# The MLP of a one-chip layer in seven block products for eight

**Trace summary.** The page is one execution under the profiler, slowest core; times in us unless marked ns, Lnnn a source line. Parts: engine busy times, 40 slices in busy tenths (PEclk is TensorE's granted clock), DMA queues, the critical chain, the costliest instruction groups (busy, mean ns, idle before and its releaser), DMA issues.

```text
span 2680.6 us, 31728 instructions; the slowest of 8 cores (2672.6 to 2680.6 us)
## 1 busy us (share of the span) xinstructions
PE 2619.7 (98%) x13304; PEld 1220.4 (46%) x13304; DVE 698.2 (26%) x727; ACT 379.3 (14%) x399; POOL 148.8 (6%) x280
## 2 busy tenths in 40 slices
PE   5999999999999999999999999999999999999999
PEld 3544444444444444444444444444444444444454
DVE  6410244445567203202301310320230130031023
ACT  4511233311123210010010001001001001100100
POOL 0000000000000000000000000000000000000000
PEclk9999999999999999999999999999999999999999
DMA  9430232332212222122123213212212321321399
GB/s 220 112 60 1 40 64 58 71 104 40 36 29 40 43 53 44 20 48 47 24 33 58 36 24 55 40 22 50 43 20 40 56 32 28 56 40 20 63 234 300
DMA packets 64122, 161.07 MB, mean 60 GB/s; under 512 B 10089, under 2 KB 20329, under 8 KB 61426
## 3 DMA queue, kind: packets, MB, share of 16 engines
q0 software_dynamic: 41504, 95.47, 22.3%
q1 hardware_dynamic: 22482, 63.57, 7.6%
HBM read 233.46 MB, written 21.01 MB: 95 GB/s over the span
## 4 chain that ended last, share of the span: by engine, by line
PE 96%; DMA 2%; issue 1%; DVE 1%; ACT 0%; DVEq 0%; SPq 0%; ACTq 0%; POOLq 0%
PE pt_a L895 16%; PE pt_b L895 16%; PE pt_a L913 14%; PE pt_b L913 14%; PE pt_a L675 8%; PE pt_a L832 4%; PE pt_b L832 4%; PE pt_b L816 4%; PE pt_a L855 2%; PE pt_b L942 2%; PE pt_b L855 2%; PE pt_a L942 2%; PE pt_a L789 1%; DMA pool<-in_w_p 1%; DMA pool<-x 1%
## 5 line engine op out<-in xcount | busy, mean ns | idle before, releaser
L895 PE MATMUL pt_a<-bufB,pool 128*128 128x512 bf16 x2048 | 447.3, 379 | 0.0
L895 PE MATMUL pt_b<-bufB,pool 128*128 128x512 bf16 x2048 | 447.3, 379 | 0.0
L913 PE MATMUL pt_a<-pool 128*128 128x512 bf16 x1792 | 395.9, 379 | 0.0
L913 PE MATMUL pt_b<-pool 128*128 128x512 bf16 x1792 | 395.9, 379 | 0.0
L1156 DVE TENSOR_TENSOR bufA<-pt_a,bufA 128x2048 bf16<-128x2048 f32 x48 | 110.0, 2292 | 884.8 <-PE pt_a L913 884.8
L895 PEld LDWEIGHTS pt_a<-bufB,pool 128*128 128x128 bf16 x2048 | 200.6, 98 | 241.4
L895 PEld LDWEIGHTS pt_b<-bufB,pool 128*128 128x128 bf16 x2048 | 200.2, 98 | 241.9
L913 PEld LDWEIGHTS pt_b<-pool 128*128 128x128 bf16 x1792 | 175.5, 98 | 211.3
L913 PEld LDWEIGHTS pt_a<-pool 128*128 128x128 bf16 x1792 | 175.2, 98 | 211.6
L675 PE MATMUL pt_a<-bufA,pool 128*128 128x512 bf16 x1024 | 230.6, 386 | 2.8 <-DVE pool L1045 2.8
L1268 ACT ACTIVATE pool<-pt_a,b_c 128x2048 bf16<-128x2048 f32 x32 | 62.9, 1967 | 1141.2 <-PE pt_a L895 1141.2
(11 more groups left out here) (178 smaller groups left out, 1574.0 us busy)
## 6 DMA issues: line engine op xcount, KB each, us to landing
pool<-w_p POOLq DMA_DIRECT2D x64, 512.0 KB, 5.1
pool<-w_p POOLq DMA_DIRECT2D x112, 256.0 KB, 3.6
pool<-x SPq DMA_DIRECT2D x16, 1024.0 KB, 8.9
bufB<-x SPq DMA_DIRECT2D x32, 512.0 KB, 19.0
out<-bufB SPq DMA_DIRECT2D x32, 512.0 KB, 17.8
pool<-in_w_p POOLq DMA_DIRECT2D x16, 512.0 KB, 8.5
pool<-out_w_p POOLq DMA_DIRECT2D x16, 512.0 KB, 5.2
pool<-wa_p POOLq DMA_DIRECT2D x16, 256.0 KB, 6.0
```

The source lines that it names most:

```text
L895: i = e.matmul(pt[mh % 2][:, g * SEG:(g + 1) * SEG], w1sl(mh)[:, k * 128:(k + 1) * 128], B(k, g * SEG, (g + 1) * SEG), start=(k == 0), sto ...
L913: i = e.matmul(pt[m % 2][:, g * SEG:(g + 1) * SEG], w2ring(n)[:, k * 128:(k + 1) * 128], pool2[:, k * D + g * SEG:k * D + (g + 1) * SEG], ...
```

**Timings so far.**

- time, median of 2 runs (lowest to highest): 2820.74 us (2683.25 to 2958.24)
- the profiled execution's own time: 2682.5 us
- its span, slowest core (of 2672.6 to 2680.6): 2680.6 us
- TensorE busy: 2619.7 us, 98%
- VectorE busy: 698.2 us, 26%
- ScalarE busy: 379.3 us, 14%
- DMA: mean 60 GB/s; HBM read 233.46 MB, written 21.01 MB
- chain that ended last: TensorE 96%, DMA 2%, issue 1%, VectorE 1%
- granted TensorE clock, by core: 0.997 to 1.000

**Computes.**

```python
def _L0_attn_ref(x, ...):
    h = _layernorm(x, ln1_w, ln1_b) @ in_w + in_b
    y = _ssm_heads(h.reshape(B_, T_, N_HEADS, HEAD_DIM), A, Bm, Cm, Dm)
    x = x + (y @ out_w + out_b)
    m = _layernorm(x, ln2_w, ln2_b)
    m = jax.nn.gelu(m @ w1 + b1, approximate=False) @ w2 + b2
    return x + m

# _L0_ffn_ref: 8 experts of rank 128, the two of largest routing weight for each token
xn = _layernorm(x)
x = x + _L0_attn_ref(xn, ...) + _L0_ffn_ref(xn, router_w, Wa, Wb)
```

**Patch.** The MLP runs once for each of two groups of 1024 tokens, and in each over 4 chunks of 2048 hidden columns. A chunk is 8 units of w1 and 8 of w2 (`NU` = 128 in all). A unit takes a weight panel of 2 x 2 blocks and a token operand of 2 x 2 blocks (each 1024 features by 512 tokens) and makes its 2 x 2 results in seven products of eight matmuls, after Strassen's scheme in Winograd's form: products share PSUM banks, three for each unit, and a bank is read between one product and the next that adds to it. VectorE makes the four sums of weight blocks (`wsum`), the four sums of operand blocks (`t_ops`, `t4_op`) and the reads (`read`); ScalarE copies three banks of a w1 unit and applies four gelus. Weights are repacked on the host, 2 MB of float32 a unit, in three slots, and are read in both groups. The second group's X and running sum are parked in DRAM and fetched later, which makes room for slots and scratch in `bufA`'s other half (`strip`). The output is turned at the end of each group, in 64 pieces of 128 tokens by 512 features, between the products of units 58 to 65 and 122 to 127, the last eight pieces after the last unit. `b2` is added together with the experts' output.

```diff
-NHC = 8
+NHC = 4
+NU = 128
+ORD = [m for k in range(8) for m in (k, k + 8)]
...
+PRODUCTS = (
+    (0, 0, "B11"), (1, 1, "B21"), (0, 5, "T2"), (2, 4, "T1"), (0, 2, "T3"), (2, 6, "B22"),
+    (0, 3, "T4"),
+)
+def is_up(u):
+    return u % 16 < 8
+def ups_before(u):
+    return 8 * (u // 16) + min(u % 16, 8)
+def reads_before(u):
+    return 3 * ups_before(u) + 7 * (u - ups_before(u))
+def chunk_of(u):
+    return (u % 64) // 16
+def pieces_in(u):
+    for g in range(2):
+        i = u - 64 * g - 58
+        if 0 <= i < 8 and u < NU:
+            return [32 * g + 4 * i + n for n in range(4)]
+    return []
+def pair_end(n):
+    return 64 * (n // 32) + 57 + 2 * (n % 32 // 8)
...
+    def bank(u, x):
+        n = 3 * (u % 2) + x
+        return pt[n // 4][:, (n % 4) * 512:(n % 4) * 512 + 512]
+    def turned(n):
+        return pt[1][:, 1024 + (n % 2) * 512:1536 + (n % 2) * 512]
+    def strip(m):
+        return bufA[:, m * D + 1024:m * D + 2048]
+    def wblk(u, b):
+        if u % 3 == 2:
+            return strip(b)
+        c = (u % 3) * 7168 + b * 1024
         return pool1[:, c:c + 1024]
...
+    def wraw(u, half):
+        if u % 3 == 2:
+            return bass.AP(bufA, 2 * half * D + 1024, [[NT * D, 128], [D, 2], [1, 1024]])
+        c = (u % 3) * 7168 + half * 2048
+        return pool1[:, c:c + 2048].rearrange("p (a b) -> p a b", a=2)
+    def wsrc(u, half):
+        d = d_w1 if is_up(u) else d_w2
+        return d[chunk_of(u) * 8 + u % 8, :, half * 2048:half * 2048 + 2048].rearrange(
+            "p (a b) -> p a b", a=2)
+    t1f, t2f, t5f = (strip(m).bitcast(F32) for m in (8, 9, 10))
+    sumf = [strip(m).bitcast(F32) for m in (11, 12)]
...
+        e.wait_ge(s["p_p"], 7 * 56)
+        for b in range(2):
+            for m in (4 * b, 4 * b + 8):
+                e.wait_ge(s[f"xp{ORD.index(m + 3) % 4}"], 64)
+                e.dma_start(out=bass.AP(bufB, m * D, [[NT * D, 128], [D, 4], [1, 1024]]),
+                            in_=d_x1p[:, m:m + 4]).then_inc(s[f"xr{b}"], 16)
+        for n in range(32):
+            e.wait_ge(s["v_f"], n + 1)
+            e.dma_start(out=piece(d_out_t, n), in_=two(xo(n))).then_inc(s[f"qo{n % 4}"], 16)
+            if 2 <= n < 30:
+                e.wait_ge(s[f"qo{(n - 2) % 4}"], 16 * ((n - 2) // 4 + 1))
+                e.dma_start(out=two(xo(n + 2)), in_=piece(d_x_t, n + 2)).then_inc(
+                    s[f"gx{(n + 2) % 4}"], 16)
...
+        for u in range(NU):
+            if u == 0:
                 e.wait_ge(s["p_st"], 4)
...
+                e.wait_ge(s["v_mb"], 4)
+            elif u == 2:
+                e.wait_ge(s["rp0"], 32)
+                e.wait_ge(s["rp2"], 32)
+            elif u >= 3:
+                e.wait_ge(s["p_p"], 7 * (u - 2))
+            for half in range(2):
+                e.dma_start(out=wraw(u, half), in_=wsrc(u, half)).then_inc(s[f"wl{u % 3}"], 16)
...
+        def turn(n):
+            if n % 8 == 0:
+                e.wait_ge(s["v_rd"], reads_before(pair_end(n) + 1))
+            if n >= 2:
+                e.wait_ge(s["v_f"], n - 1)
+            p0, t = n % 32 // 8 * 2, n % 8
+            for j, m in enumerate((p0, p0 + 1, p0 + 8, p0 + 9)):
+                i = e.matmul(turned(n)[:, j * 128:(j + 1) * 128], A(m, t * 128, t * 128 + 128),
+                             ident_b[:, :], start=True, stop=True)
+            i.then_inc(s["p_f"], 1)
+        for u in range(NU):
+            up, p, n_up, n_rd = is_up(u), u % 8, ups_before(u), reads_before(u)
+            turns = pieces_in(u)
+            for j, (x, b, name) in enumerate(PRODUCTS):
+                if j == 0:
+                    e.wait_ge(s[f"wl{u % 3}"], 32 * (u // 3 + 1))
+                    if u == 0:
+                        e.wait_ge(s["v_e"], 31)
+                        e.wait_ge(s["a_x"], NT)
+                    elif u >= 2 and is_up(u - 2):
+                        e.wait_ge(s["a_h"], 4 * ups_before(u - 2) + 4)
+                    elif u >= 2:
+                        e.wait_ge(s["v_rd"], reads_before(u - 2) + 7)
+                    if u == 64:
+                        e.wait_ge(s["xr0"], 32)
+                        e.wait_ge(s["xr1"], 32)
+                elif j == 1:
+                    if u == 1:
+                        e.wait_ge(s["v_e"], 32)
+                    if u >= 2:
+                        e.wait_ge(s["v_rd"], reads_before(u - 2) + (1 if is_up(u - 2) else 2))
+                elif j == 2:
+                    e.wait_ge(s["v_ws"], 4 * u + 2)
+                    if up:
+                        e.wait_ge(s["a_cp"], 3 * n_up + 1)
+                    else:
+                        e.wait_ge(s["v_rd"], n_rd + 1)
+                elif j == 3:
+                    if u >= 2:
+                        e.wait_ge(s["v_rd"], reads_before(u - 2) + (3 if is_up(u - 2) else 6))
+                elif j == 4:
+                    e.wait_ge(s["v_ws"], 4 * u + 3)
+                    if up:
+                        e.wait_ge(s["a_cp"], 3 * n_up + 2)
+                    else:
+                        e.wait_ge(s["v_rd"], n_rd + 3)
+                elif j == 5:
+                    e.wait_ge(s["v_ws"], 4 * u + 4)
+                    if up:
+                        e.wait_ge(s["a_cp"], 3 * n_up + 3)
+                    else:
+                        e.wait_ge(s["v_rd"], n_rd + 4)
                 else:
...
+                    e.wait_ge(s["v_rd"], n_rd + (2 if up else 5))
+                if u == 0 and j == 2:
+                    e.wait_ge(s["v_tx"], 32)
+                if u == 64 and j == 2:
+                    e.wait_ge(s["v_tx"], 40)
+                if not up and p == 0 and j == 0:
+                    e.wait_ge(s["a_h"], 4 * n_up - 4)
+                if not up and p == 0 and j == 2:
+                    e.wait_ge(s["v_th"], 4 * n_up - 4)
                 for k in range(8):
...
+                    if not up and p == 0 and k == 7:
+                        if j == 0:
+                            e.wait_ge(s["a_h"], 4 * n_up - 3)
+                        elif j == 1:
+                            e.wait_ge(s["a_h"], 4 * n_up)
+                        elif j == 2:
+                            e.wait_ge(s["v_th"], 4 * n_up - 1)
+                        elif j == 6:
+                            e.wait_ge(s["v_th"], 4 * n_up)
+                    i = e.matmul(bank(u, x), wblk(u, b)[:, k * 128:(k + 1) * 128],
+                                 X_(name, k) if up else H_(name, k),
+                                 start=(k == 0 and j in (0, 1, 3)),
+                                 stop=(k == 7), skip_group_check=(j not in (0, 1, 3)))
+                i.then_inc(s["p_p"], 1)
+                if turns and j in (1, 2, 4, 5):
+                    turn(turns[(1, 2, 4, 5).index(j)])
+        for n in range(56, 64):
+            turn(n)
...
+        def t_ops(opnd, k, sem, n):
+            e.tensor_tensor(opnd("T1", k), opnd("B12", k), opnd("B11", k), ALU.subtract
+                            ).then_inc(s[sem], 1)
+            e.tensor_tensor(opnd("T3", k), opnd("B22", k), opnd("B12", k), ALU.subtract
+                            ).then_inc(s[sem], 1)
+            e.wait_ge(s[sem], n + 1)
+            e.tensor_tensor(opnd("T2", k), opnd("B22", k), opnd("T1", k), ALU.subtract
+                            ).then_inc(s[sem], 1)
+        def t4_op(opnd, k, sem, n):
+            e.wait_ge(s[sem], n + 3)
+            e.tensor_tensor(opnd("T4", k), opnd("B21", k), opnd("T2", k), ALU.subtract
+                            ).then_inc(s[sem], 1)
+        def wsum(u, j):
+            if u >= NU:
+                return
+            if j == 0:
+                e.wait_ge(s[f"wl{u % 3}"], 32 * (u // 3 + 1))
+                if u == 2:
+                    e.wait_ge(s["rp0"], 64)
+                    e.wait_ge(s["rp2"], 48)
+                e.tensor_tensor(wblk(u, 4), wblk(u, 2), wblk(u, 3), ALU.add).then_inc(s["v_ws"], 1)
+            elif j == 1:
+                e.wait_ge(s["v_ws"], 4 * u + 1)
+                e.tensor_tensor(wblk(u, 5), wblk(u, 4), wblk(u, 0), ALU.subtract
+                                ).then_inc(s["v_ws"], 1)
+            elif j == 2:
+                e.tensor_tensor(wblk(u, 2), wblk(u, 0), wblk(u, 2), ALU.subtract
+                                ).then_inc(s["v_ws"], 1)
+            else:
+                e.wait_ge(s["v_ws"], 4 * u + 2)
+                e.tensor_tensor(wblk(u, 6), wblk(u, 1), wblk(u, 5), ALU.subtract
+                                ).then_inc(s["v_ws"], 1)
+        for i in range(3):
+            norm2(i)
+        for i in range(NT):
+            m = ORD[i]
+            if i + 3 < NT:
+                norm2(i + 3)
+            if i % 2:
+                k = i // 2
+                e.wait_ge(s["a_x"], i + 1)
+                for q in (i - 1, i):
+                    e.wait_ge(s[f"xp{q % 4}"], 16 * (q // 4 + 1))
+                t_ops(X_, k, "v_tx", 4 * k)
+                t4_op(X_, k, "v_tx", 4 * k)
+            if i == 14:
+                for j in range(4):
```

(235 more changed lines are left out.)

140 lines of the change are left out of this document (25 added, 115 removed), and 3 rows, old and new, of the table SEMS.

**Outcome.** Run time went down by 6.1%.

| | before | after |
|---|---|---|
| time, median of all runs (lowest to highest) | 2734.87 us (2681.77 to 3141.24), 10 runs | 2521.63 us (2516.99 to 2833.24), 11 runs |
| ratio after to before | | 0.9388, 95% interval 0.9376 to 0.9400 |
| span of the profiled execution, slowest core | 2680.6 us | 2516.2 us |
| TensorE busy, matmuls | 2619.7 us, 13304 | 2418.3 us, 12280 |
| VectorE busy | 698.2 us | 1313.9 us |

The change makes the kernel 6.1% faster. Both medians, and the 2820.74 us of the table before, contain executions in which the cores of one die ran slower; the ratio leaves those out, and by it the time is 2517 us against 2681 to 2682 us.

What follows compares the result with a forecast made beforehand. TensorE was taken to bound the MLP: 2682.5 us before, minus 221 for the matmuls removed, plus 8 for stalls and 8 for the last pieces, gave 2478 us, predicted between 2455 and 2545 us.

Steps and rivals of the forecast that it cites:

- main term: In the MLP, 1024 matmuls of 512 columns go, all on TensorE's path: 1024 x 0.2159 = 221 us saved.
- the tail: At the end, the last eight pieces are turned and stored with no products left to hide them: 8 us.
- the turning matmuls: In the MLP, the 256 matmuls that turn the output stay, so they add no saving.
- The matmul's price: In the MLP, a TensorE matmul of 512 columns takes 0.2159 us, from 32 in 6.91 us.
- VectorE's work fits beside a unit's matmuls: In a w2 unit, VectorE's reads and sums take 7.4 us of 12.1 us, 10.2 us with four finishing adds.
- The doubled weight traffic lands in time: MLP weights, read twice, 2 MB of source a unit, land in about 8 us with about 14 us allowed.
- The strongest rival: MLP weight loads: eight cores' doubled traffic halves load rate, 16 us a unit, about 2980 us; slower by over 2%, 0.07.
- Stalls of 8 us: A few stalls in the MLP where the second group's operands are formed (four sums of 2048 columns, twice): 8 us.

**Why the prediction was right in its main term and wrong in its stalls.**

The main cause of the measured outcome is the number of matmuls: 1024 of 8192 products of 512 columns went, at 0.2159 us each, 221 us, on an engine that had no gap. With one product a unit put back and nothing else changed, the kernel took 1.0148 times the time of the kernel before, 204 us more than with seven products. The prediction was 2478 us, between 2455 and 2545 us; the time by the ratio is 2517 us (median of all runs 2521.63 us). It reckoned from the 2682.5 us of the profiled execution, not from the median of 2820.74 us then in hand, and so forecast a fall of 205 us; the fall was 164 us. Of the 41 us between them 30 are stalls inside the MLP that were put at 8 us and measured 38, and 13.7 are a later start that had no term; the tail and the turning matmuls gave 2 and 1.5 us back.

- **The matmul's price, right.** 0.2159 us in both kernels, with eight in a row in one bank and a hand-over after each eight. The Trainium skill, "TensorE: Matmul & The Clock Gate", section "Wait — 56ns, not 53.3ns?", states 215.7 ns for 512 columns once warm; both traces agree.
- **VectorE's work fits beside a unit's matmuls, right.** 0.691 us a read of 512 columns and 0.69 us a weight sum of 1024 (0.65 was estimated); busy 279 of 500 us in the steady stretch, with TensorE busy 500 of 500.
- **The doubled weight traffic lands in time, right.** Two loads of 1 MB of source landed in about 7.2 us each (8 us for both was reckoned, 14 allowed). The strongest rival had loads at half their rate, 16 us a unit and 2980 us in all, more than twice what was measured. What the weight loads do to other transfers beside them was not weighed.
- **Stalls of 8 us, wrong in size: 38 us.** This is the step that failed. The prediction counted VectorE's work where the second group's operands are formed, and that four finishing adds a unit fit in 10.2 us of 12.1. It did not count what an add waits for. The first group's pieces of x pass through four slots, and a load was issued only behind the add two pieces before it. A trip of load, add and issue took 9.2 us for two pieces, 4.6 us a piece, while four were asked for in each unit of 13.0 us, one every 3.2 us. The adds waited 39 us for x; as they stand in VectorE's in-order stream ahead of the reads on which TensorE depends, TensorE lost 22.5 us of them and about 12 us more in clock (granted 0.86 to 0.91). Without the reload of x the kernel took 2483 us, with VectorE busy 51.7 of 60 us and TensorE without a wait at that place.
- **The front, left out: 13.7 us.** The weights of the first unit were issued last in GpSimd's queue, behind the experts' weights, and landed 11.4 us late for VectorE; with them issued earlier, the kernel took 2508 us. A second wait, 7.1 us, came from four norms ahead of VectorE's first reads.
- **The tail, 8 us: 6.1 us.** Right.

How much of a trip is bare latency and how much is traffic is settled only in part. With the reload's bytes sent to a scratch that nobody waits for, 23 of the 34 us came back, now as waits for stores that landed in 10.5 us instead of 3.7. With loads issued a piece further ahead the kernel took 2508 us: the landing of a store came into the trip, and a piece still took 4.2 us. With that, the first unit's weights early and the same bytes asked for more slowly, three pieces to a unit, it took 2487 us, and TensorE's waits at the change of group fell from 22.5 to 8.6 us. So the wait is one of pace, trips against requests, and how long a trip takes goes with what else is in flight: the loads of x issued beside a unit's weight loads took 8.6 to 11.3 us, the others 4.2 to 5.4. How much each gives was not separated.

**What to carry to other kernels.**

Where TensorE has no gap, a scheme that trades matmuls for VectorE sums is worth its matmuls at their traced price, if the sums and reads fit beside each product. Then look at the places where the steady order breaks (start, change of group, end): an engine that works in order passes every late operand on to the engine behind it. For each ring of slots, compare its pace with the pace at which pieces are asked for, before counting busy time. The pace is the number of pieces that the program lets be under way, which can be fewer than the slots, divided by the whole trip, with the DMA times of a loaded stretch.

**What the runs showed of the hardware.**

- In the changed kernel a 256 KB load of x in the chain landed in 4.2 to 5.4 us or in 8.6 to 11.3 us within the same 100 us, at a DMA share of 0.7 to 0.8, and the long ones were those issued within 2.1 us of a unit's two weight loads. The median of 5.9 us hides it.
- Idle time of TensorE cost half as much again: 22.5 us of waits at the change of group, each of 1 to 4 us, were followed by about 12 us of slower matmuls. Eight matmuls that usually span 1.89 us spanned up to 3.57 us after a wait, almost twice as long: from 1674.3 to 1677.0 us, in the longest of them, the granted clock was 0.50, the lower of its two levels (1.2 GHz for 2.4).
- Hand-overs between TensorE and VectorE every 1.73 us cost nothing visible: 500 us without a gap in TensorE's stream.
